# A metaformer kernel: the second mean of each gate quarter in a bank of its own, the inverse deviation ahead of the last gate step, and the feed-forward's first norm among the last plane convolutions

**Profile.** How to read it: one execution, slowest core, us unless ns; L and a number is a source line. 1 busy time by engine, 2 the same in 40 slices (tenths; PEclk the granted TensorE clock), 3 DMA queues, 4 the chain that set the end, 5 groups by cost and what they waited for, 6 DMA issues and landing times.

```text
span 1774.9 us, 25397 instructions
## 1 busy us (share of the span) xinstructions
PE 1652.8 (93%) x8966; PEld 1560.4 (88%) x8966; DVE 1155.5 (65%) x1778; ACT 506.7 (29%) x757; POOL 248.2 (14%) x146
## 2 busy tenths in 40 slices
PE   4978778899999999999889989999999999999996
PEld 3756657799999999999768878999999999999996
DVE  4889889767777776566576877554454455554453
ACT  2133221333343442588633332301111111111110
POOL 1222322222222221000222322000000000000000
PEclk7767576899999999999989999999999999999998
DMA  7443331000000000100001000120010011100897
GB/s 174 105 93 89 76 103 37 7 1 1 0 0 0 0 0 25 36 24 12 0 1 37 19 18 27 51 78 24 24 47 24 24 60 56 51 24 24 62 125 56
DMA packets 111177, 71.63 MB, mean 40 GB/s; under 512 B 74212, under 2 KB 102806, under 8 KB 110998
## 3 DMA queue, kind: packets, MB, share of 16 engines
q1 hardware_dynamic: 106327, 70.87, 19.2%
q10 hardware_dynamic: 4800, 0.09, 0.2%
HBM read 56.70 MB, written 16.19 MB: 41 GB/s over the span
## 4 chain that ended last, share of the span: by engine, by line
PE 81%; DVE 11%; issue 5%; ACT 2%; POOL 0%; ACTq 0%; DVEq 0%; POOLq 0%
PE bank L1472 35%; PE bank L1115 10%; PE bank L1105 10%; PE bank L1294 8%; PE bank L1568 4%; PE bank L777 3%; PE bank L274 2%; PE bank L761 2%; PE bank L1513 1%; PE bank L317 1%; PE bank L740 1%; PE bank L281 1%; DVE hh L1678 1%; DVE SQ L343 1%; DVE D L287 1%
## 5 line engine op out<-in xcount | busy, mean ns | idle before, releaser
L1472 PE MATMUL bank<-xhi,kwl 128*128 (+1 forms) x1024 | 349.5, 341 | 0.0
L1472 PE MATMUL bank<-xlo,kwh 128*128 (+1 forms) x1024 | 348.6, 340 | 0.0
L1472 PE MATMUL bank<-xhi,kwh 128*128 (+1 forms) x1024 | 348.3, 340 | 0.2 <-DVEq L1930 0.2
L1874 DVE TENSOR_TENSOR prod<-sgk,bank 128x392 f32<-128x392 f32 x128 | 71.9, 562 | 270.2 <-ACT sgk L1857 270.2
L1857 ACT ACTIVATE sgk<-bank 128x392 f32<-128x392 f32 x128 | 63.7, 498 | 535.8 <-PE bank L1831 280.2
L1472 PEld LDWEIGHTS bank<-xhi,kwh 128*128 128x128 f32 x1024 | 192.7, 188 | 0.5 <-issue 0.5
L1472 PEld LDWEIGHTS bank<-xlo,kwh 128*128 128x128 f32 x1024 | 192.5, 188 | 0.0
L1472 PEld LDWEIGHTS bank<-xhi,kwl 128*128 128x128 f32 x1024 | 192.2, 188 | 0.0
L1115 PE MATMUL bank<-HH,wq 128*128 128x392 f32 x512 | 184.4, 360 | 5.3 <-DVE HL L1180 5.3
L1105 PE MATMUL bank<-XH,wq 128*128 128x392 f32 x512 | 172.1, 344 | 3.1 <-DVE XH L960 3.1
L1115 PE MATMUL bank<-HL,wq 128*128 128x392 f32 x512 | 174.2, 340 | 0.0
(11 more groups left out here) (210 smaller groups left out, 2871.5 us busy)
## 6 DMA issues: line engine op xcount, KB each, us to landing
cwraw<-in_L_conv_conv_w SPq DMA_DIRECT2D x16, 576.0 KB, 3.9
kraw<-in_L_ffn_w_gate SPq DMA_DIRECT2D x16, 512.0 KB, 3.6
kraw<-in_L_ffn_w_up SPq DMA_DIRECT2D x16, 512.0 KB, 4.6
y_d<-XC SPq DMA_DIRECT2D x8, 784.0 KB, 3.9
fin<-y_d SPq DMA_DIRECT2D x8, 784.0 KB, 8.3
out<-fin SPq DMA_DIRECT2D x32, 196.0 KB, 11.2
X<-in_x SPq DMA_DIRECT2D x12, 392.0 KB, 6.3
raw<-in_L_ffn_up_kernel SPq DMA_DIRECT2D x8, 512.0 KB, 5.5
```

The lines of the kernel that those rows point to most:

```text
L1472: mm = nc.tensor.matmul(dst, w(t), v(t), start=t == 0 and k == 0, stop=t == n - 1 and k == 2)
L1874: nc.vector.tensor_tensor(prod[:, f, :], sgk[:, f, :], banks[2 + f][:, 0:TC], ALU.mult).then_inc(k_prod, 1)
```

**Old kernel.**

| what | value |
|---|---|
| time, median of 3 runs (lowest to highest) | 1775.36 us (1773.49 to 1775.83) |
| the profiled execution: its time, its span | 1776.81 us, 1774.9 us |
| TensorE matmul busy | 1652.8 us, 93% |
| VectorE busy | 1155.5 us, 65% |
| ScalarE busy | 506.7 us, 29% |
| GpSimd busy | 248.2 us, 14% |
| chain that ended last | TensorE 81%, VectorE 11%, issue 5%, ScalarE 2% |

**Computes.**

```python
x = x + _L0_conv_ref(_ln_c(x), ...)      # the gate stage
t = _to_tokens(x)
t = t + _L0_ffn_ref(_ln_t(t), ...)       # the feed-forward, its first norm is _ln_t
...
def _ln_c(v, eps=1e-06):                 # norm over the 512 channels of each token
    m = jnp.mean(v, axis=1, keepdims=True)
    s = jnp.var(v, axis=1, keepdims=True)
    return (v - m) / jnp.sqrt(s + eps)
...
def _zpool(x, axis):
    return jnp.stack([jnp.mean(x, axis=axis), jnp.max(x, axis=axis)], axis=1)
...
# _gate: 7x7 convolution of the two pooled planes, batch norm, relu, sigmoid
g_hw = _gate(_zpool(x, 1), ..., 0)
g_ch = _gate(_zpool(x, 3), ..., 1)
g_cw = _gate(_zpool(x, 2), ..., 2)
gate = (g_hw[:, None, :, :] + g_ch[:, :, :, None] + g_cw[:, :, None, :]) * (1.0 / 3.0)
return x * gate
```

**Modification.**

- The second half's mean goes to bank 1 instead of bank 0, without waiting for the first half's norm, and stands ahead of the spread of the first half on TensorE; the transposes of the channel maximum, which use bank 1, wait until that mean has been subtracted.
- VectorE takes the reciprocal for the next quarter's first half before the last gate step (the counter `gated` is raised by one at the start so that the norm waits for that step); the second half is centred before the channel maximum, and its reciprocal is taken before `channel_stats`. ScalarE takes the root before it copies a transposed weight piece.
- In the last quarter the feed-forward's first norm uses bank 3: its mean stands between the two image convolutions, its variance and spread between the groups of plane matmuls; VectorE centres before the third weight piece is coded, and normalises and splits before the first gate step instead of after it.
- Two waits ahead of the feed-forward move to its third step.

```diff
@@ -269,7 +269,8 @@
 
     def ln_mean_direct(pe, n, src, b=0):
 
-        pe.wait_ge(normed, n + 1)
+        if b != 1:
+            pe.wait_ge(normed, n + 1)
...
     def ln_centre(dve, n, src, b=0):
         dve.wait_ge(mean_ready, n + 1)
+        if b == 1:
+            dve.wait_ge(normed, n + 1)
...
             pe.wait_ge(cmax_ready, q * 2 + (j + 1))
             if j == 1:
                 pe.wait_ge(stat_ready, q * 2 + 1)
+            else:
+                pe.wait_ge(centred, q * 2 + 2)
...
             turn_piece(pe, q, 1)
             ln_var_direct(pe, n)
             turn_taps(q, 0)
+            pe.wait_ge(x_loaded, q * 64 + 64)
+            pe.wait_ge(plane_relu, n + 2)
+            ln_mean_direct(pe, n + 1, lambda ct: X[:, ct, ds(q * QT + TC, TC)], 1)
             ln_spread(pe, n)
-            pe.wait_ge(x_loaded, q * 64 + 64)
-            ln_mean_direct(pe, n + 1, lambda ct: X[:, ct, ds(q * QT + TC, TC)])
             channel_means(q, 0)
             turn_back(pe, q, 0)
             turn_piece(pe, q, 2)
...
             image_conv(q, 0)
             turn_taps(q, 1)
-            image_conv(q, 1)
-            plane_tiles(q, 0, 1, 0)
-            turn_taps(q, 2)
-            pe.wait_ge(hw_relu, n + 2)
             if last:
                 pe.wait_ge(x1_ready, 1)
-                ln_mean_direct(pe, n + 2, lambda ct: X[:, ct, 0:TC])
+                pe.wait_ge(turned_kept, NQ * QP - 1 + RING)
+                ln_mean_direct(pe, nb(0), lambda ct: X[:, ct, 0:TC], 3)
+            image_conv(q, 1)
+            if last:
+                plane_tiles(q, 0, 1)
+                ln_var_direct(pe, nb(0), 3)
+                plane_tiles(q, 0, 0)
+                turn_taps(q, 2)
+                plane_tiles(q, 1, 1)
+                ln_spread(pe, nb(0), 3)
+                turn_back(pe, q, 2)
+                plane_halo(q, 0)
+                turn_back(pe, q, 3)
+                turn_taps(q, 3)
+                plane_tiles(q, 1, 0)
+                plane_halo(q, 1)
             else:
+                plane_tiles(q, 0, 1, 0)
+                turn_taps(q, 2)
+                pe.wait_ge(hw_relu, n + 2)
                 pe.wait_ge(x_loaded, q * 64 + 128)
                 ln_mean_direct(pe, n + 2, lambda ct: X[:, ct, ds(q * QT + QT, TC)])
-            plane_tiles(q, 1, 1)
-            plane_halo(q, 0)
-            turn_back(pe, q, 2)
-            if not last:
+                plane_tiles(q, 1, 1)
+                plane_halo(q, 0)
+                turn_back(pe, q, 2)
                 turn_piece(pe, q + 1, 0)
-            plane_tiles(q, 1, 0)
-            plane_halo(q, 1)
-            if last:
-                ln_var_direct(pe, nb(0))
-            turn_back(pe, q, 3)
-            turn_taps(q, 3)
-            if last:
-                ln_spread(pe, nb(0))
+                plane_tiles(q, 1, 0)
+                plane_halo(q, 1)
+                turn_back(pe, q, 3)
+                turn_taps(q, 3)
...
-            pool_eng.wait_ge(gated, q + 1)
+            pool_eng.wait_ge(gated, q + 2)
...
         def quarter(q, last):
             n = q * 2
+            ln_std(act, n, 1)
             keep_turned(act, q, 1)
-            ln_std(act, n, 1)
             ln_square(act, n + 1)
...
-            plane_act(q, 0)
-            if not last:
+            if last:
+                ln_square(act, nb(0))
+                ln_std(act, nb(0), 0, 3)
+                keep_weights(act, q, 2)
+                plane_act(q, 0)
+                keep_weights(act, q, 3)
+                plane_act(q, 1)
+            else:
+                plane_act(q, 0)
                 keep_turned(act, q + 1, 0)
-            ln_square(act, n + 2)
-            plane_act(q, 1)
-            if last:
-                ln_std(act, nb(0), 0)
-            keep_weights(act, q, 2)
-            keep_weights(act, q, 3)
+                ln_square(act, n + 2)
+                plane_act(q, 1)
+                keep_weights(act, q, 2)
+                keep_weights(act, q, 3)
...
-            ln_centre(dve, q * 2 + j, X[:, :, ds(q * QT + j * TC, TC)])
+            ln_centre(dve, q * 2 + j, X[:, :, ds(q * QT + j * TC, TC)], j)
...
         def quarter(q, last):
-            ln_rstd(dve, q * 2)
+            dve.wait_ge(gated, q + 1)
             norm_end(q, 0)
+            norm_start(q, 1)
             channel_max(q, 0)
-            norm_start(q, 1)
             quant_codes(dve, q, 0)
             quant_scaled(dve, nc.vector, q, 0)
             quant_largest(dve, q, 1)
             quant_scales(dve, q, 1)
             quant_codes(dve, q, 1)
+            ln_rstd(dve, q * 2 + 1)
             channel_stats(q, 0)
-            ln_rstd(dve, q * 2 + 1)
             quant_largest(dve, q, 2)
...
             column_pools(q, 0)
+            if last:
+                ln_centre(dve, nb(0), xchunk(0), 3)
             quant_scales(dve, q, 2)
             quant_codes(dve, q, 2)
             quant_largest(dve, q, 3)
             quant_scales(dve, q, 3)
-            quant_codes(dve, q, 3)
-            if last:
-                ln_centre(dve, nb(0), xchunk(0))
-            else:
-                norm_start(q + 1, 0)
-            first, second, third = gate_steps(dve, q)
-            first()
             if last:
                 ln_rstd(dve, nb(0))
-                ln_apply(dve, nb(0), D[:])
+            quant_codes(dve, q, 3)
+            first, second, third = gate_steps(dve, q)
+            if last:
+                ln_apply(dve, nb(0), D[:], 3)
                 dve.wait_ge(back_turned, NQ * QP + RING)
                 dve.wait_ge(normed, normed_by(nb(0)))
                 split_normed(dve, 0)
+                first()
                 last_gates.extend((second, third))
             else:
+                norm_start(q + 1, 0)
+                first()
                 quant_largest(dve, q + 1, 0)
                 quant_scales(dve, q + 1, 0)
                 second()
+                ln_rstd(dve, q * 2 + 2)
                 third()
 
         last_gates = []
+        dve.sem_inc(gated, 1)
         norm_start(0, 0)
         batch_norm_vector(dve)
         quant_largest(dve, 0, 0)
         quant_scales(dve, 0, 0)
+        ln_rstd(dve, 0)
         quarters(dve, quarter)
         return last_gates
...
+                if not back and f == 2:
+                    pe.wait_ge(weights_kept, NQ * QP + RING)
+                    pe.wait_ge(cw_kept, NQ + 1)
                 if f >= 2:
                     down(c, f - 2)
             down(c, FT - 2)
             down(c, FT - 1)
 
-        pe.wait_ge(weights_kept, NQ * QP + RING)
         pe.wait_ge(plane_relu, NQ * 2 + 2)
-        pe.wait_ge(cw_kept, NQ + 1)
         chunk(0, False, True)
         with pe.Fori(0, NCH - 2) as i:
```

**Estimate beforehand.** VectorE was taken to pace the gate stage's quarters. A 2.0 us loss in the first quarter, 9.9 us gained in quarters two to four and 2.5 us at the end sum to -10.4 us: 1765.0 us, range 1759.0 to 1771.0.

**Outcome.** Run time went down by 0.86%.

| what | before | after |
|---|---|---|
| time, median (lowest to highest) | 1775.21 us (1773.49 to 1775.83) | 1759.43 us (1759.39 to 1761.8) |
| ratio, with its 95% interval | | 0.9914 (0.99 to 0.9928) |
| the profiled execution's span | 1774.9 us | 1759.9 us |

The account below looks back on a forecast made before the run.

Parts of the forecast that it names:

- the three terms of the sum: Whole change: 2.0 us lost in the first quarter, 9.9 us gained in quarters two to four, 2.5 us at the end.
- The main cause: Starts of quarters two to four: VectorE's waits for spread and second mean leave the path, at best 4.5 us per quarter.
- VectorE paces the gate stage: Gate stage: VectorE paces the quarters and idles at each start, 2.12 and 2.41 us in the third.
- The term for the starts: Starts of quarters two to four: 3.3 us gained each, 9.9 us together, the mean ahead partly delaying the spread.
- The step on the first quarter: First quarter: no gate step hides the mean ahead of the spread, and the channel maximum comes behind; 2 us lost.
- The term for the end: End of the gate stage: the feed-forward norm's 4.01 us wait goes, the last plane's activation wait stays; about 2.5 us gained.
- TensorE does the same work: End of the stage: with mean, variance and spread between the convolutions, TensorE's work is unchanged, without the norm's 4.01 us wait.
- The other side: All four quarters: low-clock mean holds the spread, 2 us lost each, no end gain, 1783 us; slower by over 0.2%: 0.03.

**Why the prediction was right in kind and too small.**

The forecast was 1765.0 us (1759.0 to 1771.0); the measured time is 1759.43 us, just inside its low edge. The gain was 15.8 us where 10.4 us were forecast. That it lies inside the range is in part luck. By the traces the three terms of the sum came to 12.1 + 0.1 + 4.9 = 17.1 us, each better than forecast; taken off the kernel before, that would be, as an estimate, 1758 us, below the range. Losses of some 2.4 us that the forecast did not have brought the time back.

- **The main cause is the one that was named.** VectorE stood idle at the start of the second to fourth quarter, waiting for the spread of the inverse deviation and for the second mean, and the change took both waits away: at the third quarter's start the wait for the spread went from 2.12 to 0.39 us and the wait for the second mean from 2.41 to 0.24 us. With the quarter starts alone changed the kernel took 1767.31 us against 1776.91 us (ratio 0.995), with the end of the stage alone 1770.5 us against 1777.2 us (0.9966); the two parts add up to the whole. At the starts the two steps overlap: by the traces the mean ahead of the spread keeps 9.2 of the 12.1 us without the early reciprocal, and the early reciprocal 6.4 us without the early mean.
- **VectorE paces the starts, not the whole quarters.** The prediction said that VectorE paces the gate stage. In the third quarter's remaining 55 us, behind the start, the chain that ended last lay on TensorE for some 37 us before, and for some 46 of 57 us after. So the waits at the starts were worth taking away, but slower work on TensorE behind them lengthens the quarter (last point below).
- **The term for the starts was too small.** The prediction took 3.3 us for each of quarters two to four, 9.9 us, because the mean ahead of the spread would hold it 1 to 3 us past the gate step. The traces show 4.04, 3.78 and 4.27 us, 12.1 us together: the mean took about 4.2 us and the spread behind it 1.03 us, so that VectorE waited only 0.4 us. The granted clock of that stretch was 0.73, where the mean before, behind a 1.99 us wait, had 0.55 in the second quarter and 0.57 in the third. The Trainium skill ("TensorE: Matmul & The Clock Gate", Part 1, The HAM clock gate) says that "the default state is throttled, and activity releases the throttle"; this trace agrees, with the spread at 2.03 us behind 4.41 us of idle and at 1.03 us behind the mean.
- **The step on the first quarter failed.** The prediction put a loss of 2 us there, since nothing hides the mean. From the start of the variance to the first coding operation the quarter went from 18.33 to 17.85 us. The clock rose during the mean: mean and spread took 4.11 + 1.03 us instead of 5.59 + 2.03, 2.5 us less, which leaves some 2 us as the cost of the order, as forecast. In two other kernels with the same start (the end of the stage put back; the gate step put back ahead of the split) the stretch took 18.08 and 18.48 us: about nothing lost, but not always a gain. The loss was priced at the low clock that mean and spread had had in their old places.
- **The term for the end was half its size.** 2.5 us were forecast, from the 4.01 us for which the norm kept VectorE waiting, less the wait for the last plane's activation that would remain; the stretch became 4.9 us shorter. The wait was sized about right: in that stretch TensorE idled 4.7 us before and 1.6 us after, 3.1 us less, 0.65 us of it in a wait between the image convolutions that the mean now fills. The step that failed is "TensorE does the same work": it did, but at a higher clock, in 47.25 us instead of 49.04 us, and the sum had no term for that. Most of it lies in the feed-forward's first eight products, 0.96 + 0.88 us instead of 1.64 + 1.67 us.
- **A condition at the end was not named.** In the kernel before, the gate step ahead of the split of the feed-forward's input cost nothing, since it ended 4.01 us before the norm was ready. With the norm early this is no longer so: with the gate step put back ahead of the split and all else as changed, TensorE idled 4.05 us, its first eight products took 1.64 + 1.68 us, and 4.1 of the 4.9 us were gone again.
- **The clock is a part of it, but alone does not explain it.** With the old order and a copy of the mean as filler in TensorE's gap, the spread took 1.13 us, but the kernel took 1772.2 us against 1776.91 us (ratio 0.9971); the starts gained 3.1 us of 12.1. Where the rest of its gain came from is open. With the mean back behind the norm and only the reciprocal early, the wait for the spread was gone (0.20 us) though the spread ran at 2.03 us, and the kernel took 1764.82 us against 1776.91 us; with the mean early and only the reciprocal late it took 1762.96 us, which the interval does not tell from the full change.
- **The other side did not come.** It needed the mean at the low clock in all four quarters; the changed kernel's mean took 4.11 to 4.23 us in all of them. With the reciprocal put back behind the last gate step it did take 5.59 us once, and that start cost 1.67 us more than the changed kernel's, but was still 2.1 us shorter than before (16.54 against 18.65 us).
- **A small giveback was not foreseen.** In the third quarter the second half's channel means took 2.93 us in the profile before and 5.49 us in the one after, the same 32 matmuls; that is more than the 2.0 us that the quarter lost behind its start. In the other three quarters they took 5.49 us before as well, so the change may not be what brought it.

**What to carry to other kernels.**

Look for the engine that paces a loop and for the waits that it has at the seams between iterations; give the value that it waits for a buffer of its own, so that it can be formed under the last work of the iteration before. Price work moved into an idle gap of TensorE by its clock in the new place, and ask what it does to the clock of the work behind it. Where a transfer of work ends in a split or a cast that another engine waits for, put that ahead of work that nobody waits for yet.

**What the runs showed of the hardware.**

- The same four products of a mean (x8 in the profile) took 2.80 us in a busy stretch, 3.8 to 5.4 us where the clock rose on the way, and 5.6 us at the low clock throughout. The spread of a first half took 2.03 us behind 4.41 us of idle on TensorE, and 1.03 us right behind the mean.
- The level differs where no edit lies. The 32 matmuls of the second half's channel means took 2.93 us in one quarter of the profile before and 5.49 us in the quarter after it, and with the filler 2.93 us in the second quarter: 2.6 us per occurrence. The first quarter's second mean took 4.11, 4.32 and 4.73 us in three kernels that are alike up to there (the changed one, the one with the end of the stage put back, the one with the gate step ahead of the split). The Trainium skill ("TensorE: Matmul & The Clock Gate", Part 1, The HAM clock gate) calls the number of slow matmuls at a kernel's start variable from run to run; these rows agree, and show it behind the start too. Effects of 2 us were therefore read from the traces stretch by stretch, and not from medians; the nine runs of the kernel with the filler spread from 1769.26 to 1774.74 us.
- The mean among the image convolutions of the last quarter took 4.92 us, but it filled a 0.65 us wait, and the convolution behind it took 1.92 us where it had taken 3.71 us.
